# Third table part copied by ScalarE instead of VectorE, and a new order of work on four engines

## The edit

`split2` moves from VectorE (a multiplication by 1.0) to ScalarE (an activation with Copy). The bodies of GpSimd, ScalarE, VectorE and TensorE are put in another order. Calls are the same otherwise, but many letters shift by one, since a turn begins at another point of the cycle: VectorE's turn now spans six groups (lag 5 instead of 4); ScalarE keeps lag 4, GpSimd and TensorE lag 3.

```diff
@@ scalar
+            def split2(g, half):
+                act.wait_ge(sem["e_r2"], 2 * g + half + 1)
+                fn(tb[:, 2 * half:2 * half + 2, 2, :], tab_ps[half].rearrange("p (b k) -> p b k", b=2),
+                   ACT.Copy).then_inc(sem["e_t2b"], 1)
...
@@ vector
-            def split2(g, half):
-                dve.wait_ge(sem["e_r2"], 2 * g + half + 1)
-                ts(tb[:, 2 * half:2 * half + 2, 2, :], tab_ps[half].rearrange("p (b k) -> p b k", b=2), 1.0, None,
-                   ALU.mult).then_inc(sem["e_t2b"], 1)
...
-            def body(a, b, c, d, e):
+            def body(a, b, c, d, e, f):
...
-            run_groups(dve, body, 4)
+            run_groups(dve, body, 5)
```

More of the change, by code:

```diff
@@ L487, in body @@
             def body(a, b, c, d):
+                if c is not None:
+                    rows_2(c)
+                    rows_3(c)
+                    rows_4(c)
+                    h_part(c)
                 if b is not None:
+                    keep_x2(b)
+                    hold(b)
                     weights_1(b)
@@ L491, in body @@
                     weights_3(b)
-                if d is not None:
-                    finish_1(d)
+                if a is not None:
+                    cols_1(a)
                 if b is not None:
@@ L496, in body @@
                 if d is not None:
+                    finish_1(d)
+                if a is not None:
+                    cols_2(a)
+                if d is not None:
                     finish_2(d)
                 if a is not None:
-                    cols_1(a)
-                    cols_2(a)
                     split_rows(a)
@@ L505, in body @@
                     rows_1(b)
[L506 to L514, removed]
             run_groups(pool, body, 3)
@@ L715, in body @@
             def body(a, b, c, d, e):
+                if c is not None:
+                    l0_un(c)
+                    l0_ez(c)
+                if d is not None:
+                    squares(d, 1)
+                    keep_y(d, 1)
+                    relu(d, 2)
+                if c is not None:
+                    distance(c, 1)
+                if b is not None:
+                    l0_esig(b)
+                if d is not None:
+                    inv_std(d, 1)
+                if b is not None:
+                    l0_logs(b)
+                    l0_lnd(b)
+                if d is not None:
+                    squares(d, 2)
+                    keep_y(d, 2)
+                    inv_std(d, 2)
+                    relu(d, 3)
+                if b is not None:
+                    l0_lse(b)
+                if d is not None:
+                    keep_x1(d)
+                if a is not None:
+                    l0_sqx(a)
                 if b is not None:
@@ L718, in body @@
                 if d is not None:
[L719 to L722, removed]
+                    keep_y(d, 3)
+                    squares(d, 3)
+                if c is not None:
+                    l0_rs(c)
+                if d is not None:
+                    relu(d, 4)
                 if b is not None:
                     l0_w0(b)
+                if e is not None:
+                    finish(e)
+                if d is not None:
+                    inv_std(d, 3)
+                if c is not None:
+                    distance(c, 2)
+                if b is not None:
+                    l0_at2(b)
                 if c is not None:
@@ L728, in body @@
                     l0_at(b)
+                if d is not None:
+                    squares(d, 4)
+                if a is not None:
+                    l0_norm(a)
                 if c is not None:
                     split0(c, 0)
-                if b is not None:
-                    l0_at2(b)
+                if d is not None:
+                    keep_y(d, 4)
+                if c is not None:
+                    split0(c, 1)
+                if d is not None:
+                    inv_std(d, 4)
+                if c is not None:
+                    split1(c, 0)
+                    split1(c, 1)
+                if a is not None:
+                    l0_atanh(a)
+                if c is not None:
+                    split2(c, 0)
+                    split2(c, 1)
                 if e is not None:
@@ L735, in body @@
                 if c is not None:
[L736 to L749, removed]
                     distance(c, 3)
                     distance(c, 4)
-                    squares(c, 0)
+                    relu(c, 0)
                 if b is not None:
+                    distance(b, 0)
+                    l0_m(b)
                     l0_sqm(b)
@@ L756, in body @@
                     keep_y(c, 0)
-                    relu(c, 1)
-                if b is not None:
-                    l0_m(b)
                 if a is not None:
@@ L762, in body @@
                 if c is not None:
+                    squares(c, 0)
+                    relu(c, 1)
                     inv_std(c, 0)
-                if b is not None:
-                    distance(b, 0)
                 if a is not None:
                     l0_bc(a)
[L768 to L801, removed]
             run_groups(act, body, 4)
@@ L1118, in finish_b @@
                 last.then_inc(sem["fout"], 1)
-            def body(a, b, c, d, e):
+            def body(a, b, c, d, e, f):
+                if f is not None:
+                    finish_b(f)
+                if e is not None:
+                    row_hot_t(e, 3)
+                if d is not None:
+                    col_hot(d, 0)
+                if b is not None:
+                    reciprocals(b)
+                    keep_lr(b)
+                if e is not None:
+                    gamma_out(e, 2)
+                    row_hot_t(e, 4)
+                if b is not None:
+                    ranks_a(b)
+                if d is not None:
+                    row_hot(d, 2)
+                if b is not None:
+                    degrees(b)
+                if d is not None:
+                    col_hot(d, 1)
+                if e is not None:
+                    gamma_out(e, 3)
+                if d is not None:
+                    row_hot(d, 3)
+                    row_hot(d, 4)
+                if b is not None:
+                    ranks_b(b)
+                if c is not None:
+                    dot_x(c)
+                    sum_xm(c)
+                if d is not None:
+                    col_hot(d, 2)
+                if c is not None:
+                    dot_m(c)
+                if b is not None:
+                    mask_ranks(b)
+                if d is not None:
+                    col_hot(d, 3)
+                if e is not None:
+                    finish_a(e)
+                if c is not None:
+                    clip_uq(c)
+                    row_hot(c, 0)
+                    recip_un(c)
+                if b is not None:
+                    bad(b)
+                if c is not None:
+                    tanh(c)
+                if d is not None:
+                    row_hot_t(d, 0)
+                if b is not None:
+                    pairs_a(b)
+                    denominator(b)
+                if c is not None:
+                    recip_de(c)
+                if b is not None:
+                    clip_esig(b)
+                if c is not None:
+                    row_hot(c, 1)
+                if d is not None:
+                    row_hot_t(d, 1)
+                if b is not None:
+                    pairs_b(b)
+                if d is not None:
+                    gamma_out(d, 0)
+                    col_hot(d, 4)
+                    row_hot_t(d, 2)
+                if c is not None:
+                    norm0_a(c)
+                    stats0(c)
@@ L1121, in body @@
                 if b is not None:
                     exponent(b)
[L1123 to L1126, removed]
+                if c is not None:
+                    norm0_b(c)
                 if b is not None:
@@ L1129, in body @@
                 if d is not None:
[L1130 to L1143, removed]
+                    gamma_out(d, 1)
@@ L1144, in body @@
                 if a is not None:
                     x_sq(a)
[L1146 to L1205, removed]
@@ L1437, in body @@
             def body(a, b, c, d):
-                if b is not None:
-                    spread_logits(b)
                 if d is not None:
+                    row_ranks(d, 4)
                     second(d, 2)
@@ L1443, in body @@
                     add_rows(d, 1)
+                    turn_hot(d, 2)
                     second(d, 3)
-                    turn_hot(d, 2)
+                if c is not None:
+                    row_ranks(c, 0)
+                if d is not None:
                     gather(d, 4)
@@ L1449, in body @@
                 if c is not None:
-                    row_ranks(c, 0)
+                    turn_x1(c)
                 if d is not None:
                     turn_hot(d, 3)
```

(40 more changed lines are left out.)

## The computation

```python
# layer 0: hyperbolic attention, dense over all pairs of nodes
x_t   = logmap0(x)
att   = sigmoid(left[:, :, None] + right[:, None, :] + att_b) * adj
support = einsum('bij,bijd->bid', att, logmap(x_i, x_j))
x1 = layernorm(x + expmap(x, support))
# layer 1: an edge network on every pair with adj = 1
hi, hj = x1 @ W1[:H], x1 @ W1[H:]
h  = relu(hi[:, :, None, :] + hj[:, None, :, :] + b1)
y  = layernorm(h @ W2 + b2) * gamma + beta
out = layernorm(x1 + einsum('bij,bijh->bih', adj, y))
```

## Baseline

| what | value |
|---|---|
| median of 3 runs | 606.11 us (605.8 to 606.88) |
| the profiled execution | 605.71 us, span 603.9 us |
| TensorE (PE) busy | 494.3 us, 82% |
| VectorE (DVE) busy | 478.2 us, 79% |
| ScalarE (ACT) busy | 442.3 us, 73% |
| GpSimd (POOL) busy | 303.0 us, 50% |
| mean granted TensorE clock | 0.993 of full speed |
| HBM traffic | 37 GB/s over the span |

### Profiler output for the unedited kernel

How to read it: one execution, slowest core, us unless ns; L and a number is a source line. 1 busy time by engine, 2 the same in 40 slices (tenths; PEclk the granted TensorE clock), 3 DMA queues, 4 the chain that set the end, 5 groups by cost and what they waited for, 6 DMA issues and landing times. The chain is left out here.

```text
span 603.9 us, 13657 instructions
## 1 busy us (share of the span) xinstructions
PE 494.3 (82%) x3652; PEld 374.1 (62%) x3700; DVE 478.2 (79%) x1595; ACT 442.3 (73%) x1557; POOL 303.0 (50%) x884
## 2 busy tenths in 40 slices
PE   0662989989898988989898988989898988988882
PEld 0442667666666766676666766676666766665662
DVE  2557587888889888888889888888889888886644
ACT  2344887868778887868778887868778886868661
POOL 0364547556463746556463746556363746544202
PEclk9999999999999999999999999999999999999997
DMA  6111011111111011111111011111111011000000
GB/s 150 35 36 44 28 53 37 54 54 54 54 45 43 20 54 53 54 54 55 53 53 37 20 53 54 54 53 53 53 48 36 27 54 53 18 20 19 19 19 35
DMA packets 15404, 27.26 MB, mean 45 GB/s; under 512 B 2096, under 2 KB 2864, under 8 KB 15328
## 3 DMA queue, kind: packets, MB, share of 16 engines
q1 hardware_dynamic: 10720, 18.00, 9.6%
q10 hardware_dynamic: 4608, 8.39, 4.3%
HBM read 17.99 MB, written 4.19 MB: 37 GB/s over the span
## 5 line engine op out<-in xcount | busy, mean ns | idle before, releaser
L1411 PE MATMUL bank<-sj,tb 128*128 128x128 bf16 (+1 forms) x384 | 97.1, 299 | 0.8
L1423 PE MATMUL bank<-w2c,ht 128*128 128x128 f32 x640 | 92.7, 288 | 0.0
L1410 PE MATMUL bank<-si,tb 128*128 128x128 bf16 (+1 forms) x368 | 91.0, 296 | 0.9
L1423 PEld LDWEIGHTS bank<-w2c,ht 128*128 128x128 f32 x640 | 77.4, 191 | 18.3 <-issue 18.3
L693 ACT ACTIVATE sq<-bank 128x128 f32<-128x128 f32 x320 | 83.7, 281 | 4.2 <-PE bank L1423 2.8
L693 ACT ACTIVATION_READ_ACCUMULATOR sq<-bank 128x1 f32 x320 | 68.3, 213 | 0.0
L1088 DVE TENSOR_TENSOR sit<-bank,rstd 128x512 f32<-128x512 bf16 x80 | 55.0, 688 | 16.5 <-issue 9.1
L1434 PE MATMUL bank<-z,sit 128*128 128x128 f32 x512 | 67.6, 275 | 0.0
L1434 PEld LDWEIGHTS bank<-z,sit 128*128 128x128 f32 x512 | 62.3, 192 | 0.0
L340 POOL TENSOR_TENSOR w<-w,adjt 128x512 f32<-128x512 f32 x16 | 20.6, 1285 | 80.9 <-ACT w L604 80.9
L675 ACT ACTIVATE ht<-bank,b1c 128x512 f32<-128x512 f32 x80 | 55.9, 698 | 5.2 <-PE bank L1411 5.2
(11 more groups left out here) (215 smaller groups left out, 1340.9 us busy)
## 6 DMA issues: line engine op xcount, KB each, us to landing
xts<-x_t SPq DMA_DIRECT2D x16, 256.0 KB, 3.1
x_all<-x_n SPq DMA_DIRECT2D x16, 256.0 KB, 3.4
adjt<-adj_t SPq DMA_DIRECT2D x16, 256.0 KB, 2.7
adjs<-adj_n SPq DMA_DIRECT2D x16, 256.0 KB, 2.7
x_all<-x1s ACTq DMA_DIRECT2D x16, 256.0 KB, 2.7
out<-fo ACTq DMA_DIRECT2D x16, 256.0 KB, 2.4
ch<-c_fp SPq DMA_DIRECT2D x1, 416.0 KB, 4.0
cf<-c_f SPq DMA_DIRECT2D x1, 192.0 KB, 2.3
```

Of the source, the lines that this page charges most:

```text
L1410: mm(h_ps[:, cols_], tb[:, u, n, 0:128], si[:, s, cols_], start=(n == 0), stop=False)
L1411: last = mm(h_ps[:, cols_], tb[:, u, n, 128:256], sj[:, s, cols_], start=False, stop=(n == PARTS - 1))
L1423: last = mm(y_ps[:, cut(n)], ht[:, cut(n)], w2c[:, :], start=False, stop=(n == CH - 1))
```

## A guess before measuring

No engine is full; a turn is TensorE's work, some 30.0 us, plus 4.0 us of waits. Waits fall to 2.4, and 1.6 times 16 turns is 25 us off 606.1; with 1 added for fill and drain, 582 us, range 570 to 602.

## Measured

The kernel now needs 1.0% less time.

| | before | after |
|---|---|---|
| median | 606.11 us | 599.51 us (599.07 to 599.62) |
| ratio to before | | 0.9897, 95% interval 0.988 to 0.9914 |
| profiled span | 603.9 us | 597.5 us |
| busy PE / DVE / ACT / POOL | 494.3 / 478.2 / 442.3 / 303.0 us | 496.0 / 474.1 / 459.2 / 318.3 us |

The kernel became 1.0% faster, by 6.6 us, which is clear of the noise, where 24 had been forecast. The granted clock of TensorE is 0.994 of full speed (0.993 before). Moving `split2` takes its copies off VectorE (32 instructions fewer), yet VectorE's busy time falls by only 4.1 us, though the 32 copies alone had been busy for 22.1 us in the profile before: other instructions of VectorE got longer.

The account below looks back on a forecast made before the run.

Parts of the forecast that it names:

- The picture of the turn: Steady state: no engine full; a turn of 34.03 us is TensorE's work plus about 4.0 us of waits.
- TensorE's own work: TensorE in each turn: some 30.0 us of work that the change doesn't touch.
- Two of the refilled gaps: TensorE's waits for tables and relu: other work fills them; of relu's 2.1 us a turn about 1.4 should stay.
- The second edge tile: Second tile: less work between its gather and its second, with ScalarE busier there.
- The term for new waits: Crowded places of ScalarE: 1.0 us a turn added for new waits.
- the waits for sit: TensorE, third add_rows now between tables and rest1: the 0.5 us for sit goes, and 0.3 us for x1s.
- strongest way to a slower kernel: ScalarE holds second in every tile: five waits of 0.9 us, turn 34.5 us, time 614 us; slower given 0.15.
- the copy's move: split2: two 0.69 us copies and a 0.6 us wait leave VectorE, ScalarE gains two of 0.60; neither becomes full.
- Fill and drain: Outside the sixteen steady turns: some 62 us, may shift a few us either way; 1 us added.

## Afterwards

### Why the forecast of 582 us was wrong

**The picture of the turn was right.** The forecast said that no engine is full and that the turn is TensorE's work plus its waits, 4.0 us a turn. That held: in the changed kernel, GpSimd was made to wait until VectorE had finished three operations that GpSimd's work had held up, and TensorE's listed waits fell from 3.2 to 1.0 us a turn, the turn from 33.49 to 31.25 us and the kernel from 599.51 to 569.19 us. TensorE's own work, which the forecast took as 30.0 us and untouched, was 30.3 us a turn (33.49 less 3.2): a smaller miss, whose cause stays open.

**Two of the refilled gaps were right, even too small.** The forecast expected the waits of TensorE for the tables to go and those for relu to fall from 2.1 to 1.4 us a turn. The tables' wait went, and relu's fell to 0.4. The second edge tile, where less work was to stand between gather and second, did not wait: its second starts at 312.38 us with no idle time ahead of it.

**The term for new waits was mis-sized, and this is the step that failed.** One microsecond a turn was allowed, "at the crowded places of ScalarE", and the waits for sit (which `add_rows` needs) and x1s (which `turn_x1` needs), 0.8 us a turn before, were expected to go because other work stood in front of them. Instead TensorE waited 2.75 us a turn, all of it for VectorE: 1.09 for sit, 0.73 for x1s, and 0.93 for osb, the scaled sums that `turn_hot` waits for, a wait that was not among those before. So its waits fell to 3.2 us a turn and not to 2.4. Of the 34.03 us of a turn 0.5 were won instead of 1.6.

**The main cause is that VectorE's operations do not keep their length when the order changes.** The forecast took the durations of the old timeline as fixed. Writing x1s took 1.11 us before and 2.11 us after, clipping ls, a tile of layer 0, 0.43 and 1.15, because large GpSimd operations now run beside them; fo, the writing of a group's output, stayed at 2.1 to 2.2 us for the same reason, and in the new order it stands right ahead of the sit that the third add_rows needs. Letting GpSimd wait for these three operations, with no other edit, brought x1s to 1.12, ls to 0.43 and fo to 1.11 us and the kernel from 599.51 to 569.19 us. With fo's overlap alone taken away the kernel took 588.14 us, 11.4 less; with those of x1s and ls taken away it took 581.22 us, 18.3 less; the sum of 29.7 agrees with the 30.3 of all three.

That the 581.22 us without the two new overlaps lie so near the forecast of 582 is in part luck: TensorE's waits in that run were not the forecast's (for sit 1.2 us a turn where none was expected, for relu 0.3 where 1.4 were).

**The old kernel had one of them already.** Before the change it was fo's. With GpSimd waiting for fo the kernel before took 592.15 us instead of 605.59. Between the two kernels without these overlaps there are then 592.15 - 569.19 = 23.0 us: the gain of the change was there, and the two new overlaps, 18.3 us, took most of it away. That 23.0 is so close to the 24 of the forecast is again partly luck, since the wait for the tables, 10.4 us in ten turns, that the forecast counted as won had in this comparison gone from the old order as well.

**ScalarE was the wrong suspect.** The forecast's strongest way to a slower kernel was ScalarE as the engine that second waits for in every tile. It did not happen: relu's wait fell, and ScalarE's work did not hold the turn at 33.49 us, since the same work fits a turn of 31.25 us.

**Neither part of the change gained clearly by itself.** The forecast gave the copy's move no term of its own, since it filled neither engine. With the copies put back on VectorE, in the new order, the kernel took 606.26 us, as much as before the change; with the copies alone moved to ScalarE, in the old order, 605.14 us. So in the new order the place of the copies is worth some 7 us. This is a finding for the one place tried, behind VectorE's `row_hot_t` of the fourth tile.

**Fill and drain.** One microsecond was added for them; the fill grew by 3.2 us and the drain by 0.2, so the 9.8 us won between the first and the last `second` came out as 6.4 in the profiled span.

### What to carry to other kernels

Before summing a reordering from the rows of the old trace, put the timelines of VectorE and GpSimd side by side and ask which tensor_scalar operations of VectorE that work in SBUF alone will meet a GpSimd operation in the new order: here their durations were no constants. An operation whose longest or median time is a multiple of its shortest, or whose length differs between kernels without an edit, is a sign. Where GpSimd has slack (here it was idle for 47% of the span), a wait that holds it back until VectorE is through can be worth more than the reordering itself: 30.3 us here against 6.6, and no new wait of TensorE showed for it.

### What the runs showed of the hardware

A 128x512 f32 tensor_scalar from SBUF to SBUF took 0.43 us alone and 1.15 us when a GpSimd product ran beside it; the four 128x128 pieces of x1s took 1.11 us alone and 2.11 us beside one. The row of x1s after, as minimum, median and maximum in ns, shows that single pieces carry the loss (2.11 less 1.11 us is that of one):

```profile
L1028 DVE TENSOR_SCALAR x1s<-hh,mv,tiny x64: 333/343/1345, 55.4 to 553.7; 128x128 f32<-128x128 f32 x64
```

1345 less 343 is 1.0 us: the piece seems to have been held for most of a GpSimd product of 1.27 us, rather than all four to have run at a lower rate. The operation that multiplies the transposed hot from PSUM, sit, shows no such loss: it took 0.68 us at 328.25 us, while GpSimd worked on tiny columns and from 328.62 us on a product.

The Trainium skill says on its page "SBUF — State Buffer", section "Who interferes with whom", that VectorE and GpSimd share a pair of SBUF ports, that a VectorE instruction in a 2-port mode (tensor_scalar can enter one) or GpSimd holds it for the whole instruction, and that the other fully blocks. The trace agrees with it: some 1.0 us of one piece's 1345 ns is waiting, and it goes when GpSimd is held back. That these operations ran in such a mode is not shown by any run.

The loss also goes the other way. GpSimd's product with x took 1.53 us in the changed kernel, where VectorE's difference of two SBUF tensors (0.69 us at 314.97 us) had started 0.05 us ahead of it, and 1.04 us once it started behind VectorE; the next GpSimd operation started 1.50 us behind it in the one and 1.00 us in the other. The same section of the Trainium skill says that a VectorE instruction with two SBUF inputs contends with a GpSimd instruction that reads SBUF; the loss of 0.49 us, in an overlap of 0.64, agrees with it.
